# Spreading the last projections, filler products and paced weight loads at the end of an attention stage

**Profiler page.** The page is one execution under the profiler, slowest core; times in us unless marked ns, Lnnn a source line. Parts: engine busy times, 40 slices in busy tenths (PEclk is TensorE's granted clock), DMA queues, the critical chain, the costliest instruction groups (busy, mean ns, idle before and its releaser), DMA issues.

```text
span 966.3 us, 18280 instructions; the slowest of 8 cores (956.2 to 966.3 us)
## 1 busy us (share of the span) xinstructions
PE 709.7 (73%) x4968; PEld 400.8 (41%) x5048; DVE 527.0 (55%) x1377; ACT 477.0 (49%) x782; POOL 324.0 (34%) x317
## 2 busy tenths in 40 slices
PE   5830057999235787889898888889888788419996
PEld 2110023554022344455555555555566555215553
DVE  0032126777142475667667666665667544357783
ACT  0000035465053255667677756676575656126662
POOL 1043023876400343222323312222122101356874
PEclk9965568999668999999999998999999866659999
DMA  8999993653699722649677692211011493274641
GB/s 268 247 180 170 192 195 114 222 189 128 142 221 208 122 45 44 132 92 139 132 132 110 132 156 52 67 44 45 7 45 46 145 329 137 97 275 139 205 164 61
DMA packets 33677, 134.60 MB, mean 139 GB/s; under 512 B 7216, under 2 KB 8880, under 8 KB 28336
## 3 DMA queue, kind: packets, MB, share of 16 engines
q0 software_dynamic: 22784, 79.62, 41.5%
q1 hardware_dynamic: 10800, 53.82, 16.8%
HBM read 157.95 MB, written 50.33 MB: 216 GB/s over the span
## 4 chain that ended last, share of the span: by engine, by line
PE 52%; DMA 16%; DVE 13%; issue 10%; ACT 4%; POOL 2%; another core or an unknown queue 1%; DVEq 1%; SPq 0%; ACTq 0%; POOLq 0%
PE big L397 13%; PE p_d L558 11%; DMA xs<-x,idx 7%; PE p_d L543 6%; PE p_d L534 4%; DMA xtg<-xt 4%; DVE raw L859 3%; PE p_a L598 3%; DMA lx<-x 3%; PE p_t L500 2%; PE big L461 2%; DMA x<-x 2%; PE p_s L488 2%; ACT pp L972 2%; DVE p_s L809 2%
## 5 line engine op out<-in xcount | busy, mean ns | idle before, releaser
L1158 POOL TENSOR_TENSOR t<-raw,rc 128x512 bf16<-128x512 bf16 (+2 forms) x80 | 81.2, 1017 | 376.9 <-ACT raw L992 361.5
L972 ACT ACTIVATE pp<-p_s,mxn 128x384 bf16<-128x384 f32 x256 | 139.4, 584 | 92.4 <-DVE mxn L809 90.8
L397 PE MATMUL big<-w,xTs 128*128 x745 | 180.3, 393 | 3.6 <-ACT xTs L945 1.1
L809 DVE CUSTOM_DVE_ANT_0 p_s<-p_s,msk 128x384 f32<-128x384 f32 x256 | 137.5, 578 | 39.0 <-PE p_s L488 38.2
L980 ACT COPY pT<-p_t 128x768 bf16<-128x768 bf16 x128 | 102.6, 802 | 54.7 <-PE p_t L500 51.6
L397 PEld LDWEIGHTS big<-w,xTs 128*128 128x128 bf16 x768 | 75.5, 100 | 88.2 <-issue 12.8
L859 DVE TENSOR_TENSOR raw<-p_a,rsn 128x512 bf16<-128x512 f32 (+2 forms) x80 | 48.6, 608 | 81.0 <-PE p_a L569 80.4
L769 DVE SCALAR_TENSOR_TENSOR xs<-big,xs 128x512 f32<-128x512 f32 x96 | 64.8, 689 | 34.3 <-PE big L397 32.8
L920 ACT ACTIVATE lnv<-smv,epsc 128x1 f32<-128x1 f32 x48 | 14.2, 295 | 138.4 <-DVE smv L734 138.3
L413 PE MATMUL ptx<-idb,xn 128*128 128x128 bf16 x384 | 32.1, 232 | 68.2 <-ACT xn L936 68.2
L1078 POOL TENSOR_SCALAR xs<-xs,sat,sbt 128x1024 f32<-128x1024 f32 x48 | 57.4, 1196 | 54.2 <-ACT xn L936 52.3
(11 more groups left out here) (117 smaller groups left out, 1098.8 us busy)
## 6 DMA issues: line engine op xcount, KB each, us to landing
w<-wexp POOLq DMA_DIRECT2D x16, 1024.0 KB, 43.5
wexp_bf<-wexp POOLq DMA_DIRECT2D x16, 1024.0 KB, 12.2
w<-wexp_bf SPq DMA_DIRECT2D x16, 1024.0 KB, 15.4
xtg<-xt SPq DMA_DIRECT2D x5, 2048.0 KB, 18.2
lx<-x SPq DMA_DIRECT2D x18, 512.0 KB, 9.8
x<-x SPq DMA_DIRECT2D x16, 512.0 KB, 5.9
x2d<-x SPq DMA_DIRECT2D x16, 512.0 KB, 3.2
wv<-wqkv POOLq DMA_DIRECT2D x1, 2048.0 KB, 24.9
```

The costliest lines, as they stand in the source:

```text
L397: mm = t.matmul(dst, lhsT, w_k[p][k][:, bass.ds(v, 512)], start=k == 0, stop=k == KC - 1)
L809: v.tensor_tensor_reduce(sc, sc, edge, 1.0, -NEG, ALU.add, ALU.min, mxn[:, i:i + 1]).then_inc(s_mx, 1)
L972: s.activation(pp[j % 2][:, h * 384:(h + 1) * 384], p_s[:, h * 512: h * 512 + 384], AF.Exp, bias=mxn[:, i:i + 1], scale=-1.0).then_inc(s_e ...
L1158: g.tensor_tensor(t1[i % 3][:, 0:m * 128], raw[i % 4][:, 0:m * 128], rc[c % 2][:, f0:f0 + m * 128], ALU.mult).then_inc(s_t1, 1)
```

**Starting point.**

| what | value |
| --- | --- |
| median of 3 runs | 972.12 us (971.93 to 977.53) |
| profiled execution | 967.85 us, span 966.3 us on core 6 (cores 956.2 to 966.3) |
| TensorE busy | 709.7 us, 73% |
| granted clock, 700 to 760 us | 1.00 |
| granted clock, 760 to 840 us | 0.65 to 0.67 |
| TensorE busy, 720 to 740 us and 780 to 800 us | 17.53 us and 15.38 us of 20 |
| DMA share, 760 to 780, 780 to 800, 800 to 820 us | 0.78, 0.99, 0.29 |
| chain that ended last | PE 52%, DMA 16%, DVE 13%, issue 10% |

**Reference program.**

```python
x = x + 0.5 * ffn(layernorm(x))      # ffn: gate (argmax of 8), h + h @ W_expert.T, 1024 x 1024 each
x = x + attn(layernorm(x))           # 16 heads of 64, rotary, window of 128 keys to either side
x = x + 0.5 * ffn(layernorm(x))      # the same gate and experts
# x is (2, 8192, 1024), float32
```

**Patch.** Before, two projections could stand in one slot from the 100th pair on, and the fourteen left ended at pair 108; now it is one per slot, and they end at pair 117 (pairs 100 to 105, 108 to 113, 116 and 117). A list `FILL` holds the slots from pair 100 to 135 in which no projection, gate or rotary product stands: 120, 121, 124, 128, 129 and 132. In each TensorE makes four products of 512 columns into the gate's PSUM tile, which nobody reads. The sync engine issued eleven weight chunks at pair 110 in one go; now it issues one per pair from 119 to 129, each after the scores of its own pair. The residual row loads (pairs 118 and 126) and stores (124 and 132) are on the same engine in program order.

```diff
     while any(y[0] == "wo" for y in DENSE.get(_u, [])) or len(DENSE.get(_u, [])) >= (
-            2 if _u < MAIN0 + 10 or _u >= MAIN0 + 100 else 1):
+            2 if _u < MAIN0 + 10 else 1):
         _u += 1
...
+FILL = [u for u in range(MAIN0 + 100, MAIN0 + NP + 8)
+        if not (u in DENSE or u in GT_SLOT or u in ROPE)]
...
+        def keep_clock(u):
+            t.wait_ge(s_axev, sum(1 for x in GT_SLOT if x < u)
+                      + sum(len(ROPE[x]) for x in ROPE if x < u))
+            for i in range(4):
+                t.matmul(p_a[:, 0:512], idb[:], wo[:, 0:512], start=True, stop=True)
+
         for u in range(-4, END):
             j = u - MAIN0
             if 0 <= j + 1 < NP:
                 scores(j + 1)
+            if u in FILL:
+                keep_clock(u)
...
-            if u == MAIN0 + 110:
+            if u == MAIN0 + 119:
 
                 p.wait_ge(s_wcv, 16 * 2 * KC)
                 p.wait_ge(s_ro, len(R_ORD))
                 p.wait_ge(s_dn, max(D_ORD[k] for k in D_ORD if k[0] != "wo") + 1)
                 p.wait_ge(s_nm, 18)
-                for i in range(early):
-                    load_w1(i)
+            if 0 <= u - (MAIN0 + 119) < early:
+                p.wait_ge(s_sc, min(u - MAIN0 + 1, NP))
+                load_w1(u - (MAIN0 + 119))
```

**Estimate beforehand.** The prediction took TensorE, going through the slots of pairs 100 to 135 in order before the barrier, as the bound. Terms: 6.0 + 0.9 + 4 - 1 = 9.9 us gained, giving 962 us, range 957 to 967.

**Effect.** Change in run time: -1.4%.

The changed kernel takes 960.75 us (median of four runs, 959.32 to 964.33), beside 974.38 us for the kernel before in the same rounds: a ratio of 0.9864, 95% interval 0.9818 to 0.9909, so 13 us less, between 9 and 18. The prediction was 962 us, from 957 to 967. Medians here are of all executions, ratios only of those in which neither die ran slow, so the two can differ by a tenth of a per cent.

A forecast was written before the change was run, and what follows sets the result against it.

The forecast's parts named there:

- The doubled stretch: Slots 98 to 105, thought to hold twelve of fourteen doubled projections: six move out, 30.9 us falls to at most 24.9, gaining 6.0.
- The next stretch: Slots 106 to 113, 25.8 us before: a busier TensorE should hold the clock, gaining 0.9 us.
- Slots 114 to 121 and 122 to 129: Last two stretches, 52.0 us together without projections, mostly at clock 0.65 to 0.67: about 24 us each, gaining 4 us.
- the floor: Slots 114 to 129: about 24 us per stretch, a slot then being bound by the loop of scores, maximum and exponential.
- The residual load: Residual rows' load, 21.7 us behind eleven weight chunks, held up VectorE; going ahead of them is worth perhaps 1 us.
- The fillers of the tail: Fillers of slots 128 and 132 stand in the tail's chain, costing 1 us; those of 120, 121, 124 use idle time.
- The danger I named: Strongest way to the other side: low clock stays, paced chunks hold up last residual load and tail's store; 974 us.
- The start of the next phase: Weight chunks end some 15 us later, still ahead of the barrier; the last five issued after it; nothing should wait.
- the other half of that danger: Attention slots with fillers: the clock stays low in spite of them, and the fillers take twice as long.

**Why the prediction was right, and where its terms were not.**

Slot j handles pair j. Lengths of slot ranges below are medians over the eight cores of one profiled execution, each from one row tile's transpose to that of the next; the tail goes from the last of these transposes to the first product of the next phase's sort.

**The main cause.** The kernel gets faster because the last chunk's fourteen projections no longer stand two to a slot. Between two kernels that differ in nothing else (both with the weight chunks issued one per pair, both without fillers) the spread one takes 0.989 of the other's time, 10.7 us of 970; the errors of the two ratios, 0.3% each, make that 0.4%, or 4 us, either way. In their traces the part from slot 98 to the next phase goes from 124.0 to 114.7 us, 9.3 us. The whole change, by its median of 960.75 us against 974.38, is worth 13 us (9 to 18), and 12.0 us in the traces. I had said 962 us, a gain of 9.9 us from a median of 972.12. Of the 2.1 us that the traces show beyond that, 1.5 are the tail, whose sign I had wrong, so the forecast was low where its reasoning failed. In later rounds the kernel before took 969.93 and 969.18 us; the changed kernel was timed only beside the 974.38.

**The doubled stretch, forecast at 6.0 us: 6.3 us, right.** Slots 98 to 105 took 24.6 or 24.7 us in all four kernels with spread projections and 30.9 in all four without, whatever the loads and the fillers did; single cores of the latter took up to 33.8. The clock was full there before on the slowest core and 0.93 after, so the gain isn't clock. Before, TensorE had 3.75 us more work and 2.55 us more idle time, and 3.3 us of its waits were second rotary products held up by VectorE, which had to clear the one PSUM tile they share. My count was off: the stretch held ten of the fourteen doubled projections, not twelve, and five of them moved out, not six. The term did not hang on it, since it was read off the stretch next to it.

**The next stretch, 0.9 us: 1.1 us, right in size, its cause only in part shown.** Slots 106 to 113 went from 25.8 to 24.7 us though they hold more projections now. From the slowest core of before to that of after, TensorE's idle time there fell from 6.5 to 3.9 us and the granted clock rose from 0.86 to 1.00, as I had forecast. But 1.8 us of waits for a second rotary product went as well, from two slots that still held two projections each, which the forecast had not counted there, and no run parts the two.

**Slots 114 to 121 and 122 to 129, 4 us: 4.1 us, right in sum, which is luck.** I expected about 24 us each, bound by the loop of scores, maximum and exponential. They took 25.1 and 22.7 us, against 27.0 and 24.9, and cores of one execution differ: 20.5 us at a granted clock of 0.92, 22.9 at 0.79. The step that failed here is the floor: with nine fillers and doubled projections all eight cores took 20.5 us for the latter. So 24 us was no floor of the loop; the clock still set that stretch. Of the two stretches' gain, the spreading alone gives 2.8 us (24.7 and 24.4 us without fillers).

The Trainium skill, in "TensorE: Matmul & The Clock Gate", section "Part 1: The HAM clock gate", says that the low clock is the resting state and activity releases it. The traces agree: the gate product of 16 takes 1.95 us or 3.58 us, four fillers 1.04 or 1.90, and an intermediate one, 2.60 us, was followed by four fillers at the low level. Activity did release it: with the projections doubled, fillers in slots 112, 113 and 116 took the clock of slots 122 to 129 from 0.78 to 0.92.

**The residual load, 1 us of those 4: nothing, wrong.** Before, the chain that ended last held 21.7 us of the load of residual rows at pair 118, which stood behind eleven weight chunks. I read this as a delay of VectorE. With the chunks moved behind it and nothing else changed, the medians of all stretches were the same to 0.1 us, and the kernel took 1.0011 of the time of before (0.9982 to 1.0040). On the slowest core of before VectorE did wait 4.0 us for what the load brought; but on six of the eight cores, and on all eight with the chunks behind the load, it waits 2.9 us at the same place for TensorE's output product. So the load was some 1.1 us late there (an estimate from the two waits), and the slots took up all but 0.1 us of it. That a chain passes through a transfer says that it came last, and not by how much.

**The fillers of the tail, 1 us lost: 0.5 us gained against before, wrong in sign.** I counted the fillers of slots 128 and 132 as work on the chain. They are, but leaving all six out made the tail 1.3 us longer, 16.2 instead of 14.9 us: behind fillers the last tile's sixteen output products took 3.61 us, without them 5.41 to 6.18 us, and 5.3 us on most cores of the kernel before, which has none either. The term left out was the clock at which the next real work runs. All six fillers are worth 2.7 us by the traces; by times this isn't settled, as the ratios with and without them, 0.9864 and 0.9901, have intervals that overlap.

**The danger I named was real but averted by the pacing.** I took as the strongest way to a slower kernel that the weight chunks hold up the last residual load. With the eleven issued in one go at pair 119 they did: that load took 26.0 us on the slowest core, VectorE waited 16.3 us, and the tail went from 14.9 to 23.0 us; the kernel took 0.9950 of before instead of 0.9864. The chunks cannot be issued sooner once the projections are spread, because they overwrite the projections' operands. So pacing gains nothing by itself (1.0011) and is what lets the spreading keep its gain: spread and in one go gave 0.9940, spread and paced 0.9901, both without fillers. The start of the next phase did not suffer: from its sort to the end the median core took 126 to 127 us in every kernel, as forecast.

The Trainium skill's "DMA: Bandwidth & Descriptors", section "Queues, rings and completion order", says that each DMA engine takes the descriptors of one issuing engine in ring order. The 26.0 us here agree with that: the row load was issued after eleven chunks by the same engine, and the sixteen row loads of the kernel before have a median of 5.9 us.

The low clock was the other half of that danger, and it also showed once: with the projections doubled and six fillers, the stretch of slots 114 to 121 was at a clock of 0.64 and took 28.3 us instead of 27.0. Fillers that come after the clock has fallen cost more there than they return there; the next eight slots gave 2.0 us back, 22.9 instead of 24.9, so the two stretches together gained 0.7 us.

**What to carry to other kernels.**

Look for slots into which a schedule puts two pieces that pass through one buffer: the price is the work plus the wait for the drain, and lighter slots beside them can take it for nothing. When work is moved later, see what its operands' memory was to be reused for; a burst of loads that starts later will stand before small urgent loads of the same queue, and one chunk per step of the consumer, in program order with the small loads, keeps these short. A filler product is priced by the clock at which it and the next real products run, so put it before the clock falls and ahead of dense work. And before you price a transfer on the chain that ended last, try the kernel without its delay: the engine may have another wait of nearly the same length behind it.

**What the runs showed of the hardware that I had not expected.**

- With the projections doubled, three fillers more, in slots 112, 113 and 116, brought slots 122 to 129 to 20.5 us on all eight cores at a clock of 0.92, although none of the three stands in that stretch; with six it was 22.9 us, at 0.78 on the core read. The level carries over from earlier slots.
- Cores of one execution of the changed kernel split into three with 20.5 to 20.8 us and five with 22.4 to 23.3 us in that stretch; the clock goes with it, 0.91 or 0.92 on the three and 0.78 to 0.85 on the five. What decides which core gets which isn't shown. Busy time by stretch, changed kernel, core 0:

```profile
783.04:803.58 20.54, 16.56 (x159) 11.11 (x160) 9.21 (x30) 13.11 (x22) 0.00 (x0) 0.92 0.98 307
```

- A DMA share of 1.00 at 336 GB/s beside slots 114 to 121 cost them nothing: 26.97 us with it, 26.99 us at a share of 0.36.
